# Low state of half 1 from one scan, one semaphore for both cell terms, and fp32 transposes spread over the steps

### What is the reference?

```python
def lstm(x, h0, Wx, Wh, b):                       # x: (8, 256, 256), H = 256
    xW = einsum('ntd,dk->ntk', x, Wx) + b
    def step(carry, xw_t):                        # 256 steps, one after the other
        prev_h, prev_c = carry
        a = xw_t + prev_h @ Wh                    # (8, 1024)
        i, f, o = sigmoid(a[:, :H]), sigmoid(a[:, H:2*H]), sigmoid(a[:, 2*H:3*H])
        g = tanh(a[:, 3*H:])
        next_c = f * prev_c + i * g
        next_h = o * tanh(next_c)
        return (next_h, next_c), next_h
    ...
x = x + lstm(x, cond, Wx, Wh, b)
ys = cond / sqrt(256)
d = rsqrt(einsum('bi,io->bo', ys * ys, W1 * W1) + 1e-8)
x = x + einsum('bsi,io->bso', x * ys[:, None, :], W1) * d[:, None, :]
```

### What was edited?

The low part of half 1 is no longer the difference of H_all and H_hi: the sigmoid of the output gate and the tanh of the cell are written with a stride of three into a buffer `state_in`, the high part with the same stride into `H_hi1`, and one scan forms (1 x so) x tc - H_hi in fp16, so that H_lo of half 1 lies at that stride too. The fp32 state of half 1 is written after it instead of before. The forget x cell product and the tanh of the gates now count up one semaphore for each half, on which the scan of the cell waits once; TensorE's two waits on the tanh become waits on both terms. The two transposes of R stand in the steps 2 and 3 of a block (before: both in step 8), and those of x in the steps 12 and 13 (before: both in step 13); two pieces of VectorE's side work move one step earlier.

```diff
@@ -17,6 +17,7 @@
 WIN = 4
 XT_BUFS = 3
 L1_AT = 4
+TURN_AT = 12
 LATE = 12
 NEWTON = 4
 WARM_UPS = (7, 1)
...
@@ -117,12 +118,17 @@
         scan_in = [sb(f"scan_in{q}", [P, KC, 2, SLOTS * N]) for q in range(2)]
         cells1 = [sb(f"cells1{q}", [P, SLOTS * N]) for q in range(2)]
         forget = [sb(f"forget{q}", [P, KC, N]) for q in range(2)]
-        so = [sb(f"so{q}", [P, KC, N]) for q in range(2)]
-        tc = [[sb(f"tc{q}{h}", [P, N]) for h in HALVES] for q in range(2)]
-        H_hi = [sb(f"H_hi{h}", [P, WIN, WIN, N], F16) for h in HALVES]
-        H_lo = [sb(f"H_lo{h}", [P, WIN, WIN, N], F16) for h in HALVES]
+        so0 = [sb(f"so0{q}", [P, N]) for q in range(2)]
+        tc0 = [sb(f"tc0{q}", [P, N]) for q in range(2)]
+        state_in = [sb(f"state_in{q}", [P, SLOTS * N]) for q in range(2)]
+        H_hi0 = sb("H_hi0", [P, WIN, WIN, N], F16)
+        H_lo0 = sb("H_lo0", [P, WIN, WIN, N], F16)
+        H_hi1 = sb("H_hi1", [P, WIN, WIN, N, SLOTS], F16)
+        H_lo1 = sb("H_lo1", [P, WIN, WIN, N, SLOTS], F16)
+        H_hi = [H_hi0[:], H_hi1[..., SLOTS - 1]]
+        H_lo = [H_lo0[:], H_lo1[..., SLOTS - 1]]
...
@@ -229,6 +235,9 @@
         def slot(scan, i):
             return scan[..., i:SLOTS * N:SLOTS]
+        so = [[so0[q][:], slot(state_in[q], 1)] for q in range(2)]
+        tc = [[tc0[q][:], slot(state_in[q], 2)] for q in range(2)]
         def gates_of(scan, h):
...
@@ -317,19 +326,19 @@
                 for h in HALVES:
                     act.wait_ge(ig_summed[h], t)
                     nc.scalar.activation(gates_of(scan_in[r], h), ig_ps[q][h][:, 0:2, s, :], ACT.Tanh,
-                                         scale=unscale_reg).then_inc(ig_ready[h], 1)
+                                         scale=unscale_reg).then_inc(cell_terms[h], 1)
                 for h in HALVES:
                     act.wait_ge(o_summed[h], t)
-                    ins = nc.scalar.activation(so[r][:, h], o_at(q, h)[:, s, :], ACT.Sigmoid, scale=unscale_reg)
+                    ins = nc.scalar.activation(so[r][h], o_at(q, h)[:, s, :], ACT.Sigmoid, scale=unscale_reg)
                     if h == 1:
                         ins.then_inc(o1_read, 1)
                     act.wait_ge(c_ready[h], t + 1)
-                    nc.scalar.activation(tc[r][h][:], slot(cells[1 - r][h], 2), ACT.Tanh,
+                    nc.scalar.activation(tc[r][h], slot(cells[1 - r][h], 2), ACT.Tanh,
                                          scale=0.5).then_inc(tc_ready[h], 1)
                 side(n, s)
             def first_x(n):
-                act.wait_ge(x_turned, n + 1)
+                act.wait_ge(x_turned, KC * (n + 1))
                 for piece in range(4):
                     copy_xT(n, piece)
...
@@ -384,8 +394,15 @@
             for h in HALVES:
                 if h == 1:
                     nc.vector.memset(cells[0][h], 0.0).then_inc(c0_ready, 1)
-                for part in (H_hi, H_lo):
-                    nc.vector.memset(part[h][:].rearrange("p w t s -> p (w t s)").bitcast(I32), 0).then_inc(c0_ready, 1)
+                if h == 0:
+                    for part in (H_hi0, H_lo0):
+                        nc.vector.memset(part[:].rearrange("p w t s -> p (w t s)").bitcast(I32), 0).then_inc(c0_ready, 1)
+            for q in range(2):
+                nc.vector.memset(state_in[q][:], 0.0).then_inc(state_set, 1)
+            for part in (H_hi1, H_lo1):
+                nc.vector.memset(part[:], 0.0).then_inc(state_set, 1)
+            dve.wait_ge(state_set, 3)
+            nc.vector.memset(H_hi1[..., 0], -1.0).then_inc(state_set, 1)
             for q in range(2):
                 nc.vector.memset(scan_in[q][:].rearrange("p k d s -> p (k d s)"), 0.0).then_inc(scan_set, 1)
...
@@ -448,17 +466,12 @@
                 dve.wait_ge(forget_ready, t + 1)
                 for h in HALVES:
                     nc.vector.tensor_tensor(slot(scan_in[r][:, h, 1], 2), forget[r][:, h], slot(cells[r][h], 2),
-                                            ALU.mult).then_inc(kept_ready[h], 1)
+                                            ALU.mult).then_inc(cell_terms[h], 1)
             def cell(t, h):
                 r = t % 2
-                if h == 0:
-                    dve.wait_ge(kept_ready[h], t + 1)
-                    dve.wait_ge(ig_ready[h], t + 1)
-                else:
-                    dve.wait_ge(ig_ready[h], t + 1)
-                    dve.wait_ge(kept_ready[h], t + 1)
+                dve.wait_ge(cell_terms[h], 2 * (t + 1))
                 nc.vector.tensor_tensor_scan(cells[1 - r][h], scan_in[r][:, h, 0], scan_in[r][:, h, 1], 0.0,
                                              ALU.mult, ALU.add).then_inc(c_ready[h], 1)
...
@@ -466,17 +479,23 @@
                 r, w = t % 2, (t + 1) % WIN
                 dve.wait_ge(tc_ready[h], t + 1)
-                nc.vector.tensor_tensor(H_hi[h][:, w, w, :], so[r][:, h, :], tc[r][h][:], ALU.mult).then_inc(hi_made[h], 1)
+                nc.vector.tensor_tensor(H_hi[h][:, w, w, :], so[r][h], tc[r][h], ALU.mult).then_inc(hi_made[h], 1)
             def hidden(t, h):
                 r = t % 2
-                nc.vector.tensor_tensor(H_all[:, t // BT % 2, h, t % BT, :], so[r][:, h, :], tc[r][h][:],
+                nc.vector.tensor_tensor(H_all[:, t // BT % 2, h, t % BT, :], so[r][h], tc[r][h],
                                         ALU.mult).then_inc(full_made[h], 1)
             def hidden_lo(t, h):
                 w = (t + 1) % WIN
+                if h == 1:
+                    dve.wait_ge(hi_made[1], t + 1)
+                    nc.vector.tensor_tensor_scan(H_lo1[:, w, w].rearrange("p s i -> p (s i)"), state_in[t % 2][:],
+                                                 H_hi1[:, w, w].rearrange("p s i -> p (s i)"), 0.0,
+                                                 ALU.mult, ALU.subtract).then_inc(lo_made[1], 1)
+                    return
                 dve.wait_ge(full_made[h], t + 1)
                 nc.vector.tensor_tensor(H_lo[h][:, w, w, :], H_all[:, t // BT % 2, h, t % BT, :], H_hi[h][:, w, w, :],
                                         ALU.subtract).then_inc(lo_made[h], 1)
...
@@ -589,11 +608,12 @@
                         split_lo(1, i_cols, scale_i)
                 if t == NB * BT - 1:
                     return
-                for h in HALVES:
-                    hidden_hi(t, h)
-                    hidden(t, h)
-                for h in HALVES:
-                    hidden_lo(t, h)
+                hidden_hi(t, 0)
+                hidden(t, 0)
+                hidden_hi(t, 1)
+                hidden_lo(t, 0)
+                hidden_lo(t, 1)
+                hidden(t, 1)
                 side(n, s)
             dve.wait_ge(ys_rep_ready, KC)
...
@@ -678,12 +698,12 @@
         @block.tensor
         def _(pe):
-            def turn_x(n):
-                pe.wait_ge(x_loaded[n % 2], 16 * (n // 2 + 1))
-                for k in range(KC):
-                    ins = nc.tensor.transpose(xT_ps[:, k * P:(k + 1) * P], x_in[:, n % 2, k * P:(k + 1) * P], ident[:])
-                ins.then_inc(x_turned, 1)
+            def turn_x(n, k):
+                if k == 0:
+                    pe.wait_ge(x_loaded[n % 2], 16 * (n // 2 + 1))
+                nc.tensor.transpose(xT_ps[:, k * P:(k + 1) * P], x_in[:, n % 2, k * P:(k + 1) * P],
+                                    ident[:]).then_inc(x_turned, 1)
             I, G, F, O = range(GATES)
...
@@ -717,12 +737,10 @@
             def l1_product(k, half):
                 cols = slice(half * P, (half + 1) * P)
-                nc.tensor.matmul(y_ps[:, cols], Z[:, k], w1_sb[:, k, cols], start=(k == 0), stop=(k == KC - 1))
-            def l1_turn():
-                for k in range(KC):
-                    ins = nc.tensor.transpose(r_ps[:, k * P:(k + 1) * P], R[:, k], ident[:])
-                ins.then_inc(l1_ready, 1)
+                return nc.tensor.matmul(y_ps[:, cols], Z[:, k], w1_sb[:, k, cols], start=(k == 0), stop=(k == KC - 1))
+            def l1_turn(k):
+                nc.tensor.transpose(r_ps[:, k * P:(k + 1) * P], R[:, k], ident[:])
             def norm_product(half, k):
...
@@ -757,23 +775,28 @@
                             pe.wait_ge(bias_scaled_ready, 1)
                         gates_from_bias(n + 1, *CHUNKS[s - BT // 2])
                 if n > 0:
+                    if s == L1_AT - KC:
+                        pe.wait_ge(R_ready, KC * n)
+                        pe.wait_ge(demod_ready, 1)
+                        if n > 1:
+                            pe.wait_ge(o_ready, 2 * (n - 1))
+                    if L1_AT - KC <= s < L1_AT:
+                        l1_turn(s - L1_AT + KC)
                     if s == L1_AT:
                         pe.wait_ge(Z_ready, KC * n)
-                        pe.wait_ge(demod_ready, 1)
                         if n > 1:
                             pe.wait_ge(yd_ready, 2 * (n - 1))
-                            pe.wait_ge(o_ready, 2 * (n - 1))
```

(55 more changed lines are left out.)

### Where does the old version spend its time?

One profiled execution on the slowest core, in us unless ns is written; L12 is line 12 of the kernel. 1 busy time (PEld: TensorE's weight loads), 2 busy tenths in 40 slices (PEclk: granted clock), 3 DMA queues, 4 the chain that ended last, 5 costly groups with the idle time before them and its releaser, 6 DMA issues.

```text
span 491.2 us, 31629 instructions
## 1 busy us (share of the span) xinstructions
PE 475.9 (97%) x13145; PEld 431.6 (88%) x13145; DVE 359.9 (73%) x2739; ACT 264.6 (54%) x1869; POOL 7.3 (1%) x19
## 2 busy tenths in 40 slices
PE   9999999999999999999999999999999999999996
PEld 6888989889899898989989898898988989898785
DVE  6677777777777777777777777777777777777776
ACT  3655555464555555555565555555555565555553
POOL 5000000000000000000000000000000000000000
PEclk9999999999999999999999999999999999999999
DMA  6000000000000000000000000000000000000000
GB/s 226 15 4 3 5 26 4 4 25 4 26 4 16 14 5 26 3 26 5 3 26 5 25 4 23 7 4 27 3 25 5 3 25 5 14 5 15 4 5 25
DMA packets 5664, 8.60 MB, mean 18 GB/s; under 512 B 624, under 2 KB 5008, under 8 KB 5520
## 3 DMA queue, kind: packets, MB, share of 16 engines
q1 hardware_dynamic: 5360, 6.44, 4.5%
q10 hardware_dynamic: 160, 0.14, 0.1%
HBM read 4.48 MB, written 2.10 MB: 13 GB/s over the span
## 4 chain that ended last, share of the span: by engine, by line
PE 86%; ACT 7%; DVE 3%; issue 2%; DVEq 0%
PE ig_ps L786 32%; PE fo_ps L786 26%; PE ig_ps L705 6%; PE fo_ps L705 6%; PE ig_ps L791 5%; PE fo_ps L791 3%; ACT scan_in L319 3%; PE side_ps L720 3%; DVE H_hi L469 3%; ACT so L323 3%; ACT tc L327 2%; PE ig_ps L714 1%; PE side_ps L883 1%; PE side_ps L685 1%; PE side_ps L724 1%
## 5 line engine op out<-in xcount | busy, mean ns | idle before, releaser
L786 PE MATMUL ig_ps<-H_hi,wh_hi 128*128 128x32 f16 x2550 | 237.1, 176 | 0.0
L786 PE MATMUL ig_ps<-H_hi,wh_lo 128*128 128x32 f16 x2550 | 237.1, 176 | 0.0
L786 PE MATMUL fo_ps<-H_hi,wh_hi 128*128 128x32 f16 x1530 | 179.7, 181 | 10.4 <-DVE H_hi L469 2.7
L786 PE MATMUL fo_ps<-H_hi,wh_lo 128*128 128x32 f16 x1530 | 173.0, 176 | 0.0
L786 PEld LDWEIGHTS ig_ps<-H_hi,wh_hi 128*128 128x128 f16 x2550 | 167.7, 96 | 0.0
L786 PEld LDWEIGHTS ig_ps<-H_hi,wh_lo 128*128 128x128 f16 x2550 | 155.1, 96 | 0.0
L786 PEld LDWEIGHTS fo_ps<-H_hi,wh_hi 128*128 128x128 f16 x1530 | 109.3, 96 | 50.5 <-DVE H_hi L469 44.7
L786 PE MATMUL ig_ps<-H_lo,wh_hi 128*128 128x32 f16 x1275 | 147.6, 176 | 0.0
L315 ACT ACTIVATE forget<-fo_ps 128x16 f32<-128x16 f32 x255 | 46.9, 184 | 186.3 <-PE fo_ps L791 186.3
L791 PE MATMUL ig_ps<-H_lo,wh_hi 128*128 128x8 f16 x1275 | 140.0, 166 | 0.0
L450 DVE TENSOR_TENSOR scan_in<-forget,spare_ps 128x8 f32<-128x8 f32 x256 | 42.5, 166 | 102.8 <-ACT forget L315 102.3
(11 more groups left out here) (124 smaller groups left out, 729.8 us busy)
## 6 DMA issues: line engine op xcount, KB each, us to landing
out_dram<-o_sb SPq DMA_DIRECT2D x16, 128.0 KB, 2.3
x_in<-in_x_dram SPq DMA_DIRECT2D x15, 128.0 KB, 2.9
wh_sb<-in_L_cond_Wh_dram SPq DMA_DIRECT2D x2, 512.0 KB, 4.3
wx_sb<-in_L_cond_Wx_dram SPq DMA_DIRECT2D x2, 512.0 KB, 6.4
w_sb<-in_L_cond_weight_dram SPq DMA_DIRECT2D x1, 256.0 KB, 6.8
x_in<-in_x_dram ACTq DMA_DIRECT2D x1, 128.0 KB, 5.4
bias_rows<-in_L_cond_b_dram SPq DMA_DIRECT2D x3, 4.0 KB
cond_sb<-in_cond_dram ACTq DMA_DIRECT2D x1, 8.0 KB
```

Source lines behind the costliest of these rows:

```text
L786: return nc.tensor.matmul(to[:, window, :], w[:, k, cols], part[k][:, s % WIN], start=False, stop=True, skip_group_check=True)
```

### What were the times without the change?

| what | before |
|---|---|
| median of 3 runs | 495.11 us |
| profiled execution, its own time | 493.06 us |
| its span | 491.2 us |
| PE (TensorE matmul) busy | 475.9 us (97%) |
| DVE (VectorE) busy | 359.9 us (73%) |
| ACT (ScalarE) busy | 264.6 us (54%) |
| DMA, mean over the span | 18 GB/s |
| granted TensorE clock | 9 tenths or more in all 40 slices |
| usual time from one H_hi of half 0 to the next | 1.83 us |
| the same over the step with both transposes of R (237.22 to 239.07) | 1.85 us |
| the same over the step with both transposes of x (246.40 to 248.25) | 1.85 us |
| the same over a step with a last-layer product (259.24 to 261.06) | 1.82 us |

### What was expected?

A step was taken as one closed chain of about 1.83 us through TensorE, ScalarE and VectorE, run 255 times. Gains of 5.1 x 0.8 - 1 + 0.6, about 3.7 us, gave 491.4 us; predicted 491.5, between 486.5 and 498 us.

### What happened to the run time?

The kernel now needs 0.69% less time.

The changed kernel takes 489.10 us (median of 9 executions, 488.95 to 492.25) beside 493.43 us of the kernel before on the same chip (9 executions); the ratio is 0.9931, 95% interval 0.991 to 0.9952. In some executions of every kernel the mean granted clock of TensorE is lower (0.978 to 0.986), where profiled through a stretch of the first block at 0.50 (the dip), and the time is longer, by some 2.3 us before and 2.6 us after. And there stands the time of blocks 1 to 14, from one H_hi of half 0 to the next, which the first block doesn't touch.

What follows compares the result with a forecast made beforehand.

Steps and rivals of the forecast that it cites:

- the main term: Last products of the forget gate: TensorE's wait for the low state of half 1 goes, 0.02 us a step, 5.1 us at most.
- One wait less on the scan counts as nothing: Cell's scan on VectorE: the single semaphore takes one wait instruction away, counted as no gain.
- The charge for the common semaphore: TensorE's second output gate, now bound to the kept product: stalls some 0.05 us, mostly inside slack; charged 1 us.
- The spread transposes: Two steps of a block, longer by 0.02 us: spreading takes that away, 2 x 15 x 0.02 = 0.6 us.
- The strongest way to the other side: Products of half 1 reading every third fp16 element: 3 ns more each, 10.7 us, giving 502 us; slower had chance 0.20.

### Why the prediction came out right, and where its terms were off

The forecast was 491.5 us (486.5 to 498), a gain of 3.7 us from 495.1 us. The kernel went from 493.43 to 489.10 us, ratio 0.9931, a gain of 3.4 us by the ratio. Total and direction were right, and so was the mechanism of the main term; the sizes were not, and they cancelled, so that the total fits so well is in part luck. (Below, a block is 16 steps; blocks 1 to 14 leave out the first and the last; "at the full clock" are the executions with a mean granted clock of 0.995 or more.)

**The main cause: the low state of half 1 comes sooner.** The prediction said that a step waits, ahead of its last forget product, for the low state of half 1, and that forming it by one scan straight behind the high part takes that wait away. That is what the runs show. Over 224 steps the two last forget products, which need that state, start 26 and 36 ns behind the product ahead of them before the change and 25 and 25 ns after it, 25 ns being the unhindered distance. With the scan added alone to the kernel before, the distances were 25 and 25 ns too; the kernel took 490.17 us, ratio 0.9942, and a block fell from 29.33 to 29.17 us. With the fp32 state put back ahead of the scan in the changed kernel, one line moved, they were 28 and 36 ns; the kernel took 492.65 us where the change took 489.04 us (both at the full clock), and the low state was again complete 0.44 us after the start of the high part instead of 0.41 us.

**Its size was put too high.** The prediction read 0.02 us a step off one step, whose pair of products took 0.07 us in place of 0.05 us, made 5.1 us of it and took four fifths, 4.1 us. Measured were 0.16 us a block, 0.01 us a step, 2.5 us over 255 steps; the pause itself is 12 ns on the mean, 16 ns in the step that was read. With starts printed to 0.01 us, one step can't give a term of 0.02 us; a mean over a block (29.33 us, the step being 1.833 us) can.

**"One wait less on the scan counts as nothing" was the step that failed.** Before, VectorE stalled in a few steps for up to 0.35 us with nothing in the profile to hold it, 1.9 us in blocks 1 to 14. With the common semaphore, hence two waits fewer a step, the stalls are gone, both in the changed kernel (0.1 us) and with the semaphores added alone to the kernel before (0.1 us); they stay with the scan alone (1.6 us) and with the transposes alone (1.8 us); with half 0 on two semaphores again, one wait a step more, they are 1.0 us. Two kernels with nearly equally many instructions (31623 and 31622), whose steps were 1.82 and 1.89 us long, stalled in the same steps, the slower one in two more, so the stalls follow the place in the instruction stream and not the time. The trace of the kernel before says more of that place, when VectorE's records are counted from the first, waits included: its seven stalls in blocks 1 to 14 are at the records 575, 703, 831, 1983, 2111, 2239 and 2367, all of them 63 more than a multiple of 128, and 0.66 to 0.95 us behind the start of each an 8 KB packet of an instruction queue starts; among that queue's packets is a series with one for about every 128 of VectorE's records (125 to 139). At the 15 other such places of these blocks no step is longer. So it is likely the loading of VectorE's code, but that is only argued: no run changed the loading, and why the other places, in the changed kernel all of them, cost nothing stays open. The Trainium skill (Runtime: NRT & Kernel Launch, section Instruction fetch mechanics) says that code is fetched in blocks (of 16 KiB; the packets here are 8 KB, and the measurement decides) while the engine runs on and that crossing a block is mostly hidden; the runs agree that it is mostly hidden, and show up to 0.35 us where, if it is this, it is not.

**The charge for the common semaphore was too low.** The prediction gave 1 us for TensorE waiting, at the second output gate, for the kept product too. With half 0 on two semaphores again a block of the changed kernel fell from 29.21 to 29.08 us: 0.12 us a block, some 1.9 us for the kernel. The wait shows as 0.06 us between two products where 0.025 us is unhindered. That much the prediction had, and most of it is slack, as it said; but it hurts where TensorE has side work to finish: the steps with a last-layer product took 1.84 us instead of 1.82 us. So the semaphore's two effects nearly cancel: some 1.8 us of stalls taken away, some 1.9 us of TensorE's time added; the kernel with two semaphores for half 0 took 488.22 us where the change took 489.04 us (both at the full clock).

**The spread transposes were sized right alone, but not together.** Forecast 0.6 us; alone they saved 0.5 us in blocks 1 to 14 (412.51 to 412.02 us). Beside the common semaphore they are worth more: with the semaphore alone, the two steps with both transposes took 1.90 us, and in the changed kernel no step of a block does. That is the likely reason why the parts measured one by one (2.4 us gained, 0.5 lost, 0.5 gained in blocks 1 to 14) come to 2.4 us and the whole to 3.55 us; no run had the semaphore and the spread transposes without the scan.

**The strongest way to the other side did not come.** It was that products which read every third fp16 element take 3 ns more each (the prediction counted some 14 of them ahead of the forget and half 0 gates; the kernel's order has 12). From the first product of the step to the first one that needs the low state of half 1, which is unhindered before the change too, the mean time is 0.490 us before, 0.492 us after and 0.489 us with the scan alone. One product's length grew a little (mean 176 to 180 ns for the input gates with the scan alone), but not the distance from one to the next.

### What carries over to other kernels?

In a step that is one closed chain, order each engine's operations by who waits for the result: an operation that only a later block needs stood ahead of the one that the next product needs, and moving it back there alone cost 3.6 us. A semaphore that joins two producers saves a wait for the consumer that needs both, but delays a consumer that needed one; join only where no other engine reads it, or the saving is paid for elsewhere. And an unexplained "issue" gap on an engine with many small instructions can move or vanish when instructions are added or taken away, so take differences of 0.4% apart by steps before they are put down to what was changed.

### What did the runs show that was not expected?

- VectorE's stalls went with the instructions that it issues and not with the time: 1.9, 1.0 and 0.1 us in blocks 1 to 14 with 31629, 31366 and 31122 instructions in the kernel. The number alone doesn't set them: with 31623 (the scan alone) they were 1.6 us and stood in other blocks (4 to 6 and 11 to 13, before 2, 3 and 9 to 11).
- One redundant wait ahead of the scan put its start from 0.20 to 0.27 us behind the first kept product, 0.07 us a step, and made the kernel 508.69 us; before the change the scan had a wait of its own too, on another semaphore, and started 0.19 us behind (267.75 to 267.94 us; 0.20 us on the mean of 224 steps). Why stays open.
- The granted clock was 0.50 (the 1.2 GHz level) from about 18 to 38 us in the profiled execution after, and 1.0 (2.4 GHz) ahead of it and behind it. TensorE was busy throughout that stretch and for 1.97 of the 2 us ahead of it, but for only 1.10 of the 2 us ahead of those. 4 of 9 executions after and 9 of 31 before had the lower mean clock. In the kernel with one wait more ahead of each scan such a stretch came also in block 12, from 384 to 387 us, with TensorE busy for 1.72 of the 2 us ahead of it. The view by stretches of the kernel after (us; busy time of PE, PEld, DVE, ACT, POOL; granted clock; DMA share; GB/s):

```profile
14.00:16.00 2.00, 1.10 (x27) 0.93 (x26) 0.79 (x7) 0.89 (x6) 0.00 (x0) 1.00 0.09 29
16.00:18.00 2.00, 1.97 (x63) 1.78 (x60) 1.29 (x10) 1.48 (x8) 0.00 (x0) 0.90 0.03 8
18.00:20.00 2.00, 2.00 (x57) 2.00 (x55) 1.33 (x10) 1.26 (x8) 0.00 (x0) 0.50 0.01 4
...
36.00:38.00 2.00, 2.00 (x52) 1.91 (x49) 1.66 (x13) 0.91 (x7) 0.00 (x0) 0.50 0.03 8
38.00:40.00 2.00, 2.00 (x62) 1.75 (x59) 1.54 (x14) 1.14 (x8) 0.00 (x0) 0.98 0.00 0
```

What decides whether an execution has the dip was not tried.
